# Attention over a graph on eight cores: two row maxima, the first over 28 of the 32 key tiles, and the biases added on VectorE

### What does this kernel compute?

```python
x_bar = mean(x, axis=0)
lQ, lK, lV = masked_x @ Wlq, x @ Wlk, x @ Wlv + blv
gQ, gK, gV = masked_x @ Wgq, x_bar @ Wgk, x_bar @ Wgv + bgv
es, eV = masked_x @ Wes, masked_x @ Wev + bev
local = where(adj, lQ @ lK.T / 16, -1e9)
glob = gQ @ gK.T / 16
m = max(max(local, axis=1), glob, es)
le, ge, ee = exp(local - m), exp(glob - m), exp(es - m)
denom = sum(le) + ge + ee
res = le / denom @ lV + ge / denom * gV + ee / denom * eV
out = layernorm(x + maximum(res, masked_x))
```

### What does the change do?

The last four tiles (`LATE`) get a maximum of their own. The first maximum covers tiles 0 to 27, is folded to one half by VectorE, transposed ahead of the scores of tile 31 and reduced ahead of the last mask. The maximum of the late tiles is taken in pieces between the units of the second stage; their scores are shifted by the highest of all rivals. The sums of the first 28 tiles are moved out of PSUM, scaled, while the late tiles start new sums, and VectorE adds the two. ScalarE begins the first exponentials before the self values. Self values and global values leave PSUM by VectorE, with the bias added, and GpSimd forms the differences of the biases in the first stage.

```diff
-TAIL = 6
+LATE = 4
+FIRST = KT - LATE
@@ TensorE
-for t in range(KT):
+for t in range(KT - 1):
     scores(t)
+turn_top()
+scores(KT - 1)
+spread_top()
 global_key()
+global_value(0)
 global_query()
-turn_top(0)
-turn_top(1)
-self_values(0)
-self_values(1)
-spread_top()
-self_values(2)
-self_values(3)
-for g in range(NG - TAIL // GT):
+global_value(1)
+for t in range(QT):
+    self_values(t)
+for g in range(FIRST // GT):
     weigh_group(g)
+    if g == 6:
+        turn_late_top()
+    if g == 8:
+        spread_late_top()
 for t in range(QT):
-    for p in range(KT - TAIL, KT):
+    pe.wait_ge(first_taken, t + 1)
+    for p in range(FIRST, KT):
         ...
-        if t > 0 and p == KT - TAIL + 1:
+        if t > 0 and p == FIRST:
             turn_sums(t - 1)
@@ ScalarE
 g_key: copy from PSUM
-g_val: copy from PSUM
+exponentials(0)
 query_hi: copy from PSUM, scaled
-for t in range(QT):
-    take_self(t)
-exponentials(0)
 exponentials(1)
 ...
+def take_first(t):
+    act.wait_ge(first_done, t + 1)
+    nc.scalar.activation(z_first[:, t], o_ps[:, t, 0:VW], ACT.Copy, scale=shares[:, t, 0:1]).then_inc(first_taken, 1)
-    take_sums(t)
@@ GpSimd
 for i in range(NL):
+    if i == NL - 2:
+        pool.wait_ge(bias_loaded, 48)
+        nc.gpsimd.tensor_tensor(bgv[:], bgv[:], blv[:], ALU.subtract).then_inc(bias_moved, 1)
+        nc.gpsimd.tensor_tensor(bev[:, ES:EW], bev[:, ES:EW], blv[:], ALU.subtract).then_inc(bias_moved, 1)
     values_low(i)
     ...
+pool.wait_ge(lo_ready, LATER)
 pool.wait_ge(rows_loaded, 32)
 rows 1 += rows 0
-pool.wait_ge(lo_ready, LATER)
-bev - blv; bgv - blv; g_val + bgv; e_val + bev on all four tiles
 rows 0 += blv
@@ VectorE
-nc.vector.memset(top[:], LOWEST).then_inc(top_set, 1)
+def max_of_halves():
+    n = FIRST // GT - 1
+    nc.vector.tensor_tensor(last_top[:, 1], top[:, 1], kept[:, FIRST - 1], ALU.max).then_inc(top_steps, 1)
+    nc.vector.tensor_tensor(top[:, 0], top[:, 0], kept[:, FIRST - GT], ALU.max).then_inc(top_steps, 1)
+    nc.vector.tensor_tensor(last_top[:, 0], top[:, 0], last_top[:, 1], ALU.max).then_inc(top_steps, 1)
+def late_max():
+    nc.vector.tensor_tensor(last_top[:], kept[:, FIRST:FIRST + GT], kept[:, FIRST + GT:KT], ALU.max).then_inc(late_steps, 1)
+def late_max_of_halves():
+    nc.vector.tensor_tensor(last_top[:, 0], last_top[:, 0], last_top[:, 1], ALU.max).then_inc(late_steps, 1)
+def reduce_late():
+    nc.vector.tensor_reduce(rivals[:, :, 3], across[:]..., AX, ALU.max).then_inc(late_steps, 1)
-for n in range(NG - 1):
+for n in range(FIRST // GT - 1):
     mask_pair(n)
     wide_max(n)
-two single masks, two last_max, query_lo, reduce_half(0), reduce_half(1), maximum of the two
+x_bar; mask_pair(FIRST // GT - 1); max_of_halves(); mask_pair(NG - 2)
+nc.vector.tensor_reduce(rivals[:, :, 0], across[:]..., AX, ALU.max).then_inc(top_found, 1)
+mask_pair(NG - 1)
 shift_scores(0)
 shift_scores(1)
+low_weights(0)
+query_lo
+shift_scores(2)
+take_global()
+low_weights(1)
+for t in range(QT):
+    take_self(t)        # e_val[:, t] = self_ps[t] + bev
+shift_scores(3)
-for u in range(NU):
+for u in range(2, NU):
     low_weights(u)
     if u + 2 < NU:
         shift_scores(u + 2)
+    if u == 5: late_max()
+    if u == 7: late_max_of_halves()
+    if u == 9: reduce_late(); weigh_rivals()
     ...
+def take_sums(t):
+    dve.wait_ge(tail_done, t + 1)
+    nc.vector.tensor_tensor(z[:, t], o_ps[:, t, 0:VW], z_first[:, t], ALU.add).then_inc(z_taken, 1)
```

More of the change, by code:

```diff
@@ L74, in build @@
             z_lo = sb("sums_low", [P, QT, DC, P], F32R, early)
-            sb("gap", [P, (NG - 3) * GW - DC * EW - DC * D - QT * VW - 2 * QT * D], FP32, early)
+            z_first = sb("sums_of_first", [P, QT, VW], FP32, early)
+            sb("gap", [P, (NG - 2) * GW - 32 - QT * VW - DC * EW - DC * D - QT * VW - 2 * QT * D], FP32, early)
             wev = sb("wev", [P, DC, EW], FP32, early)
@@ L147, in build @@
         q_ps = (across, spread)
[L148 to L149 removed]
+        key_ps, query_ps, value_ps = across[:, 0:DC], across[:, DC:2 * DC], s_ps[:, 0, 0:D]
+        self_ps = (top[:, 0], top[:, 1], s_ps[:, 2], s_ps[:, 3])
+        late_spread = top[:, 0]
         turned_ps = (top[:, 0], across[:])
@@ L263, in _ @@
                 values_in(7)
+                wide(blv[:], blv_in)
+                wide(bgv[:], bgv_in)
+                wide(bev[:, ES:EW], bev_in)
                 sp.wait_ge(k_lo_done, NL - 1)
@@ L335, in self_values, with turn_top @@
                         pe.wait_ge(query_lo_done, 1)
-                    if t == 1:
-                        pe.wait_ge(g_val_taken, 1)
-                    pe.wait_ge(masked, masks_through(KT - QT + t))
+                    if t >= GT:
+                        pe.wait_ge(masked, NG)
                     at = slice(P * t, P * (t + 1))
-                    three_passes(o_ps[:, t, 0:EW], lambda c: m_hi[:, c, at], lambda c: m_lo[:, c, at],
+                    three_passes(self_ps[t][:, 0:EW], lambda c: m_hi[:, c, at], lambda c: m_lo[:, c, at],
                                  lambda c: wev_hi[:, c], lambda c: wev_lo[:, c]).then_inc(e_made, 1)
[L343 to L348, removed]
+                def turn_top():
+                    pe.wait_ge(eye_loaded, 16)
+                    pe.wait_ge(top_steps, FIRST // GT + 2)
                     for t in range(QT):
                         at = slice(P * t, P * (t + 1))
-                        last = nc.tensor.transpose(turned_top[half][:, at], last_top[:, half, at], eye_sb[:])
+                        last = nc.tensor.transpose(across[:, at], last_top[:, 0, at], eye_sb[:])
                     last.then_inc(top_turned, 1)
@@ L358, in spread_top, with turn_late_top, spread_late_top @@
                     last.then_inc(top_spread, 1)
+                def turn_late_top():
+                    pe.wait_ge(late_steps, 2)
+                    for t in range(QT):
+                        at = slice(P * t, P * (t + 1))
+                        last = nc.tensor.transpose(across[:, at], last_top[:, 0, at], eye_sb[:])
+                    last.then_inc(late_turned, 1)
+                def spread_late_top():
+                    pe.wait_ge(highest_found, 1)
+                    pe.wait_ge(e_taken, QT)
+                    for t in range(QT):
+                        last = nc.tensor.transpose(late_spread[:, P * t:P * (t + 1)], highest[:, t:t + 1].broadcast_to([P, P]), eye_sb[:])
+                    last.then_inc(late_top_spread, 1)
                 def global_key():
@@ L362, in global_key @@
                     pe.wait_ge(late_loaded, 16)
-                    pe.wait_ge(masked, masks_through(KT - QT + 1))
+                    pe.wait_ge(top_found, 1)
                     for j in range(DC):
                         for c in range(DC):
[L366 to L369, removed]
+                            last = nc.tensor.matmul(key_ps[:, j:j + 1], wgk[:, c, P * j:P * (j + 1)], x_wide[:, c, 0:1],
+                                                    start=(c == 0), stop=(c == DC - 1))
                     last.then_inc(g_made, 1)
@@ L378, in global_query, with global_value @@
                     last.then_inc(g_made, 1)
+                def global_value(c):
+                    pe.wait_ge(masked, NG - 1)
+                    part = nc.tensor.matmul(value_ps, x_wide[:, c], wgv[:, c], start=(c == 0), stop=(c == DC - 1))
+                    if c == DC - 1:
+                        part.then_inc(g_val_ready, 1)
                 def weigh_high(p, t):
                     high = p_hi[:, p // GT % HIGHS, p % GT, P * t:P * (t + 1)]
-                    nc.tensor.matmul(o_ps[:, t, 0:VW], high, v_hi[:, p], start=(p == 0), stop=False)
+                    nc.tensor.matmul(o_ps[:, t, 0:VW], high, v_hi[:, p], start=(p in (0, FIRST)), stop=False)
                     nc.tensor.matmul(o_ps[:, t, 0:D], high, v_lo[:, p], start=False, stop=False)
                 def weigh_low(p, t):
-                    return nc.tensor.matmul(o_ps[:, t, 0:VW], p_lo[:, p, P * t:P * (t + 1)], v_hi[:, p], start=False, stop=(p == KT - 1))
+                    return nc.tensor.matmul(o_ps[:, t, 0:VW], p_lo[:, p, P * t:P * (t + 1)], v_hi[:, p], start=False, stop=(p in (FIRST - 1, KT - 1)))
                 def high_in(p):
@@ L398, in weigh_group @@
                         for t in range(QT):
-                            if p == 0:
+                            if p == 0 and t == 0:
+                                pe.wait_ge(g_val_taken, 1)
+                            if p == 0 and t >= GT:
                                 pe.wait_ge(e_taken, t + 1)
                             weigh_high(p, t)
+                    if GT * (g + 1) == FIRST:
+                        pe.wait_ge(lo_ready, unit(FIRST - 1) + 1)
+                        for t in range(QT):
+                            for p in range(GT * g, GT * (g + 1)):
+                                last = weigh_low(p, t)
+                            last.then_inc(first_done, 1)
+                        return
```

(73 more changed lines are left out.)

92 lines of the change are left out of this document (39 added, 53 removed).

### What did one profiled run look like?

How to read it: one execution, slowest core, us unless ns; L and a number is a source line. 1 busy time by engine, 2 the same in 40 slices (tenths; PEclk the granted TensorE clock), 3 DMA queues, 4 the chain that set the end, 5 groups by cost and what they waited for, 6 DMA issues and landing times.

```text
span 128.3 us, 1896 instructions; the slowest of 8 cores (125.7 to 128.3 us)
## 1 busy us (share of the span) xinstructions
PE 116.0 (90%) x702; PEld 102.6 (80%) x702; DVE 104.3 (81%) x131; ACT 72.9 (57%) x119; POOL 56.1 (44%) x40
## 2 busy tenths in 40 slices
PE   6996999999999999999969999999999994999710
PEld 5673688888888888887969989999999984999600
DVE  6808649999999999999549899999999998156691
ACT  4009739597397073541268789784699983334400
POOL 8400099699799667797200000399300000012350
PEclk9999999999999999999999999999999999599996
DMA  2899997939968999987300000000000000000004
GB/s 85 109 253 272 309 328 213 327 134 268 287 220 190 298 246 305 319 233 69 25 0 0 5 0 0 0 0 5 0 0 0 5 0 0 0 0 0 0 3 164
DMA packets 5736, 14.99 MB, mean 117 GB/s; under 512 B 608, under 2 KB 2272, under 8 KB 5728
## 3 DMA queue, kind: packets, MB, share of 16 engines
q1 hardware_dynamic: 5728, 14.88, 41.9%
HBM read 14.35 MB, written 0.52 MB: 116 GB/s over the span
## 4 chain that ended last, share of the span: by engine, by line
PE 51%; DVE 29%; DMA 6%; ACT 5%; issue 5%; SPq 1%; DVEq 0%
PE scores_then_sums L282 35%; DVE weights_low L739 14%; DVE scores_kept L734 11%; DMA masked_x_T<-in_mxT 6%; PE scores_then_sums L382 2%; PE scores_then_sums L386 2%; PE scores_then_sums L383 2%; ACT weights_high L495 2%; ACT scores_kept L496 2%; PE scores_then_sums L290 1%; PE spread L290 1%; PE top L282 1%; DVE masked_x_low L651 1%; SPq L236 1%; PE scores_then_sums L376 1%
## 5 line engine op out<-in xcount | busy, mean ns | idle before, releaser
L382 PE MATMUL scores_then_sums<-values_high,weights_high 128*128 128x258 f32 x128 | 33.4, 292 | 2.7 <-DVE weights_low L739 1.8
L383 PE MATMUL scores_then_sums<-values_low,weights_high 128*128 128x256 f32 x128 | 32.7, 286 | 0.0
L382 PEld LDWEIGHTS scores_then_sums<-values_high,weights_high 128*128 128x128 f32 x128 | 24.9, 194 | 3.3 <-ACT weights_high L495 2.3
L383 PEld LDWEIGHTS scores_then_sums<-values_low,weights_high 128*128 128x128 f32 x128 | 24.8, 193 | 0.0
L739 DVE TENSOR_TENSOR weights_low<-scores_kept,weights_high 128x1024 fp32r<-128x1024 f32 (+1 forms) x18 | 22.8, 1267 | 2.4 <-ACT scores_kept L496 2.3
L282 PE MATMUL scores_then_sums<-queries_high,keys_low 128*128 128x512 f32 x62 | 24.1, 389 | 0.0
L282 PE MATMUL scores_then_sums<-queries_low,keys_high 128*128 128x512 f32 x62 | 24.1, 389 | 0.0
L282 PE MATMUL scores_then_sums<-queries_high,keys_high 128*128 128x512 f32 x62 | 24.1, 389 | 0.0
L688 DVE COPY_PREDICATED scores_kept<-mask,scores_then_sums 128x1024 f32<-128x1024 uint8 x15 | 20.0, 1336 | 3.6 <-PE scores_then_sums L282 2.0
L386 PE MATMUL scores_then_sums<-values_high,weights_low 128*128 128x258 f32 x128 | 22.4, 290 | 0.1
L582 POOL TENSOR_TENSOR keys_low<-keys_staged,keys_high 128x1024 fp32r<-128x1024 f32 x7 | 16.9, 2412 | 11.7 <-ACT keys_high L465 11.7
(11 more groups left out here) (126 smaller groups left out, 145.9 us busy)
## 6 DMA issues: line engine op xcount, KB each, us to landing
keys_staged<-in_xT SPq DMA_DIRECT2D x8, 512.0 KB, 6.2
values_staged<-in_x_keys SPq DMA_DIRECT2D x8, 512.0 KB, 8.2
mask<-in_mask SPq DMA_DIRECT2D x3, 512.0 KB, 5.0
global_weights<-in_wlate SPq DMA_DIRECT2D x1, 768.0 KB, 9.9
wlq_wlk_T<-in_wqk SPq DMA_DIRECT2D x2, 256.0 KB, 3.8
masked_x_T<-in_mxT SPq DMA_DIRECT2D x2, 256.0 KB, 7.4
keys_staged<-in_x_rows SPq DMA_DIRECT2D x1, 512.0 KB, 5.1
keys_staged<-in_mx_rows SPq DMA_DIRECT2D x1, 512.0 KB, 8.4
```

The costliest lines, as they stand in the source:

```text
L382: nc.tensor.matmul(o_ps[:, t, 0:VW], high, v_hi[:, p], start=(p == 0), stop=False)
L383: nc.tensor.matmul(o_ps[:, t, 0:D], high, v_lo[:, p], start=False, stop=False)
```

### How long did it take before?

| | before |
|---|---|
| time of two runs, us | 129.46 and 139.03 (median 134.24) |
| the profiled execution: its own time, us | 130.31 |
| the profiled execution: span of the slowest core, us | 128.3 (the eight cores: 125.7 to 128.3) |
| busy, TensorE matmul | 116.0 us (90%) |
| busy, VectorE | 104.3 us (81%) |
| busy, ScalarE | 72.9 us (57%) |
| busy, GpSimd | 56.1 us (44%) |
| chain that ended last | PE 51%, DVE 29%, DMA 6%, ACT 5%, issue 5% |

### Faster or slower?

Slower: a run takes 0.85% more time than it did.

| | before | after |
|---|---|---|
| median time, us | 130.41 (26 runs) | 131.38 (27 runs) |
| ratio of times, 95% interval | | 1.0085 [1.0057, 1.0114] |
| the profiled execution: its own time, us | 130.31 | 132.21 |
| spans of cores 0 to 7, us | 126.7, 126.4, 126.6, 128.3, 126.4, 127.1, 126.4, 125.7 | 127.8, 128.4, 128.3, 125.7, 129.5, 128.8, 130.4, 126.9 |
| busy on the slowest core: PE, DVE, ACT, POOL, us | 116.0, 104.3, 72.9, 56.1 | 117.4, 109.8, 70.7, 52.0 |

What follows compares the result with a forecast made beforehand. TensorE and VectorE were taken to share the second stage's limit, TensorE alone after the change. Idling 1.7 plus low clock 1.7, less transposes 0.9 and additions and turns 0.4, gave 2.1 off 129.5: 127.3 us, range 124.8 to 130.6.

Steps and rivals of the forecast that it cites:

- the sum: Forecast gain in the second stage: 1.7 + 1.7 - 0.9 - 0.4 = 2.1 us off the undisturbed 129.5 us.
- The shift can start near 61.7 us, 2.6 us earlier: Between the stages, VectorE's first score shift after the last mask: start near 61.7 us instead of 64.3.
- The first weighing starts near 67 us, hardly earlier than before: TensorE between the stages: self values and global query still stand ahead, so weighing starts near 67 us, hardly earlier.
- GpSimd's 8.6 us shrink by roughly half, which should disturb VectorE less: Second stage: GpSimd's 8.6 us of work shrink by roughly half, which should disturb VectorE less.
- VectorE so ends its low weights about 1.5 us earlier: Second stage: despite its added work, VectorE ends its low weights about 1.5 us earlier.
- I expect its 1.7 us of idling and the 1.7 us of low clock to go: TensorE near 101 us: with VectorE ahead, 1.7 us of idling and 1.7 us of low clock disappear.
- the two transposes of the second maximum: TensorE: the forecast took off 0.9 us for eight more transposes.
- TensorE then is the bound to the end: Second stage: once VectorE ends its low weights earlier, TensorE sets the time to the end; no separate size.
- The tail: Per query tile, only 1.4 us of weighing hides VectorE's new addition and the turns; 0.4 us taken off in all.
- The feared way to slower: Second stage: VectorE stays the limit, 4 us added work starves TensorE, four end additions lie in the chain; 130.8 us.

### Why was the prediction wrong?

The prediction was a gain of 2.1 us, from 129.5 to 127.3 (the subtraction gives 127.4); the kernel lost 0.85% [1.0057, 1.0114], 131.38 us in the median against 130.41.

**The main cause.** The change put GpSimd's work at two places where it holds up VectorE's low weights, and TensorE waited for these. The first place made the loss. GpSimd had to wait for the biases ahead of its last two values (3.4 to 5.4 us of idling), so that on the slowest core it worked through 61.8 to 66.5 us beside VectorE's first low weights. The first of these, 0.69 us by itself, took 0.94 to 2.60 us. The low part of the global query stood behind it, TensorE waited 1.2 to 2.8 us for it, and on six of eight cores then ran the self values partly or wholly at half clock, in 4.4 to 5.5 us instead of 3.1. The first weighing began 7.2 to 11.0 us after the last scores (8.3 before). With the two bias differences moved behind the last values, and nothing else changed, the kernel took 0.9972 [0.9928, 1.0015] of the time before, which takes back the whole loss. The second place kept the forecast gain from coming. Two wide additions of GpSimd in a row in the middle of the second stage made one low weight of 1.22 us take 3.4, and TensorE waited 1.2 to 1.4 us for it on every core. With the second of them held back as well, the kernel took 0.9830 [0.9756, 0.9904] of the time before. That is the forecast ratio (127.3 of 129.5 is 0.983), and so close an agreement is partly luck: the sum counted a low clock that only three of eight cores had, and no gain between the stages, where this kernel had one on the cores that kept the clock (7.0 to 7.2 us instead of 8.3).

Point by point:

- "The shift can start near 61.7 us, 2.6 us earlier" was too timid: it started 1.2 us after the last scores (60.1 us on the slowest core), where before it took 5.9 us. In the changed kernel this was lost again in the wait for the query; with the bias differences moved, the weighing began 7.0 us after the last scores on six cores, 1.3 us sooner than before.
- "The first weighing starts near 67 us, hardly earlier than before" is the step that failed. It named the self values and the global query as what stands ahead of the weighing, but had no term for a wait of TensorE for VectorE's part of the query, nor for half clock there. The move of the bias differences on GpSimd was in the diff, and the prediction looked only at GpSimd's work in the second stage. The weighing began at 65.1 to 70.0 us, on the slowest core at 70.0 (66.7 before). Counted from the last scores this gap, which the sum did not hold, grew by 1.0 us in the mean and 2.7 on the slowest core. The last scores themselves ended 0.7 us later in the mean, 0.44 of it for the four transposes that now lie ahead of the last tile, and the sum had no term for these either.
- "GpSimd's 8.6 us shrink by roughly half, which should disturb VectorE less" failed too. GpSimd's part did shrink to 5.1 us, but now it is two wide additions in a row, the first of which the change had brought in from the gap between the stages. They stretched two instructions by 1.3 and 2.2 us, 3.5 in all; before, three were stretched by 0.3, 1.6 and 1.1, 3.0 in all. TensorE waited 1.2 to 1.4 us there. With the query formed first and the second addition held back, the kernel took 0.9900 [0.9849, 0.9951], against 0.9987 [0.9935, 1.0039] with the query first alone, two intervals that just touch. With the bias differences moved and the second addition held back the ratio was 0.9830 [0.9756, 0.9904], against 0.9972 [0.9928, 1.0015] with the bias differences alone, and the weighing fell from 54.5 to 52.8 us on every core.
- "VectorE so ends its low weights about 1.5 us earlier" did not hold in the changed kernel: counted from the last scores they ended 49.7 to 53.3 us later, against 49.8 or 49.9 before. With both moves on GpSimd it was 48.3 to 48.5 us on the five cores that kept the clock, 1.4 us sooner.
- "I expect its 1.7 us of idling and the 1.7 us of low clock to go": in the kernel before, all cores had the idling and only three had the low clock. The low clock near the end went on these three (the weighing, from its first matmul to the last projection, went from 55.6 to 54.5 or 54.7 us). The idling only moved, from 101-108 us to the middle of the stage, and the two transposes of the second maximum took the rest (2 x 0.44 us, as forecast). On the cores that had kept the clock the weighing grew from 54.1 to 54.5 us. With both moves on GpSimd it took 52.8, which is 1.3 us less than before on these and 2.8 less on the three, where the sum has 2.1.
- "TensorE then is the bound to the end" held but for the wait of 1.2 to 1.4 us just named. Nothing lost in the turn came back later: the weighing took 54.4 to 54.7 us whether it began at 65.1 or at 70.0.
- The tail was right: 0.2 us of waiting for VectorE's new addition of the sums, within the 0.4 taken off.
- The feared way to slower, VectorE starving TensorE by its added work, was not what happened. With both parts of GpSimd's work moved and all of VectorE's added work kept, the kernel took 0.9830 [0.9756, 0.9904] of the time before, and the weighing 52.8 us.

Forming the query ahead of the low weights also took the loss back (0.9987 [0.9935, 1.0039]), but did not remove its cause: TensorE then waited up to 1.9 us for the self values to be moved out by VectorE, behind the same stretched instructions. From the last scores to the end of the weighing that kernel took 62.9 us in the mean, the one with the bias differences moved 61.6, and the changed kernel 63.8. What remains open is the share of the clock in the measured time. Five filler matmuls in the gap, added to the changed kernel, kept the clock at 1.00 on all cores and cut the mean gap from 9.3 to 8.2 us, but the time, 1.0121 [0.9988, 1.0253], does not decide.

The Trainium skill, page SBUF — State Buffer, section Who interferes with whom, says that a VectorE instruction with two SBUF inputs contends with a GpSimd instruction that reads SBUF, and that one with at most one SBUF input, outside its two-port modes, does not. The traces agree: 2.40 us for a low weight (both inputs in SBUF) and 0.67 us right behind it for the shift (one in PSUM), while GpSimd formed its last two values, one after the other.

### What carries over to other kernels?

When a change moves work on an engine that has slack, look at where that work now lies in time and at what shares a resource with it there, and not only at how much it is. Before an instruction on the critical path is put behind another one, read how long that other one is beside GpSimd, and not its mean. Put a DMA wait of GpSimd behind the work that could already run.

### What did the runs show of the hardware?

- TensorE's clock fell to half between the stages on some cores and not on others, for waits of about the same length: with waits of 1.2 to 1.3 us it held on three cores and fell on one; with 2.1 to 2.8 us it fell on all five cores that had them; with 0.9 to 1.1 us it still fell on one core in one kernel and on three in another; and with 0.3 us, in a gap that also holds matmuls of a single column, it fell on one core of eight (granted clock 0.73 and then 0.70, in two stretches of 3 us). So the length of the wait alone does not tell. Half clock in this gap cost 1.3 to 1.6 us on the cores where the wait was 0.9 to 1.1 us (turn 8.3 to 8.6 against 7.0). The Trainium skill, page TensorE: Matmul & The Clock Gate, section What's actually happening, says that the gate follows how busy TensorE has been of late; that filling the wait with matmuls held the clock at 1.00 on all eight cores agrees.
- Where VectorE and GpSimd contend, the one that comes later waits the other out. In the changed kernel the low weight of 1.22 us that began at 87.20 ended 1.1 us after GpSimd's addition. GpSimd waits too: its addition of `blv` to the rows took 3.42 us in the kernel before, where it began 1.1 us ahead of the end of a low weight, 2.73 in the changed kernel, where it began 0.5 us ahead of the end of the fold, and 2.43 where it met neither.
